# The half tile's low-weight pass made over 128 rows instead of 64

### What does this kernel compute?

```python
x0 = inputs; xk = inputs                      # (B, 39, 16)
for idx, (W, b) in enumerate(params):
    z = jnp.einsum('bhd,bkd,hks->bsd', x0, xk, W) + b[None, :, None]
    z = jax.nn.relu(z)
    if idx != n_layers - 1:
        half = z.shape[1] // 2
        xk = z[:, :half, :]                   # 64 of 128 rows go on
        direct.append(z[:, half:, :])
    else:
        direct.append(z)
...
h = jnp.maximum(h @ W_top1 + b_top1, 0.0)
h = jnp.maximum(h @ W_top2 + b_top2, 0.0)
y = h @ W_top3
```

### Which lines change?

The half tile's product of its high part with w_lo was a pass over 64 rows within s_highs, between the high passes and the passes over plow. It becomes a pass over all 128 rows within s_lows, right before the half tile's pass with w_hi; both wait for the low part. The upper 64 rows of w_lo for that tile, unused before, are set to zero on VectorE once at the start, from rows of x0_pair that hold zeros.

```diff
                     w, x = split_at(l, t), s_high[:, slot, t - a, :]
-                    if t == LAST:
-                        nc.tensor.matmul(z_ps[l][:, :], w_lo[0:HALF, w, :], x[0:HALF, :], start=False, stop=False)
-                    else:
+                    if t < LAST:
                         nc.tensor.matmul(z_ps[l][:, :], w_hi[:, w, :], x, start=(t == 0), stop=False)
                         nc.tensor.matmul(z_ps[l][:, :], w_lo[:, w, :], x, start=False, stop=False)
...
                     x = s_high[:, slot, t - a, :] if t == LAST else s_low[:, slot, t - a, :]
+
+                    if t == LAST:
+                        nc.tensor.matmul(z_ps[l][:, :], w_lo[:, split_at(l, t), :], x, start=False, stop=False)
                     last = nc.tensor.matmul(z_ps[l][:, :], w_hi[:, split_at(l, t), :], x, start=False, stop=(t == LAST))
...
             nc.vector.memset(x_shift[:, TILES0 - 1, :], 0.0)
+            zeros = x0_pair[:, 0, LAST, 0:S]
             nc.vector.memset(x0_pair[HALF:S, :, LAST, :], 0.0).then_inc(s_xz, 1)
...
                 dve.wait_ge(s_ws, 2 * l)
+                nc.vector.tensor_copy(w_lo[HALF:S, last_at, :], zeros[HALF:S, :])
                 last = nc.vector.tensor_copy(w_hi[HALF:S, last_at, :], w_hi[0:HALF, last_at, :])
```

### What did one profiled run look like?

How to read it: one execution, slowest core, us unless ns; L and a number is a source line. 1 busy time by engine, 2 the same in 40 slices (tenths; PEclk the granted TensorE clock), 3 DMA queues, 4 the chain that set the end, 5 groups by cost and what they waited for, 6 DMA issues and landing times.

```text
span 1351.2 us, 11404 instructions
## 1 busy us (share of the span) xinstructions
PE 1218.4 (90%) x3832; PEld 724.2 (54%) x3832; DVE 1095.3 (81%) x740; ACT 544.2 (40%) x575; POOL 854.9 (63%) x506
## 2 busy tenths in 40 slices
PE   0027779999999999999999999999999999999978
PEld 0014436566555656556656655565655555666546
DVE  2014669999899989998999989998999899999972
ACT  0001334444444444444444444443444444444434
POOL 6776557767676787776776767677875454552210
PEclk9997879999999999999999999999999999999989
DMA  5297398899998999899998999899999998886210
GB/s 109 31 224 185 68 210 188 188 183 179 212 193 187 200 207 192 198 199 214 196 195 184 178 207 195 188 197 206 193 199 193 219 196 187 190 188 160 58 42 1
DMA packets 203903, 234.43 MB, mean 173 GB/s; under 512 B 82818, under 2 KB 94963, under 8 KB 203844
## 3 DMA queue, kind: packets, MB, share of 16 engines
q1 hardware_dynamic: 147300, 151.41, 53.6%
q10 hardware_dynamic: 46560, 79.72, 26.5%
q0 software_dynamic: 9984, 2.58, 1.9%
HBM read 229.83 MB, written 3.81 MB: 173 GB/s over the span
## 4 chain that ended last, share of the span: by engine, by line
PE 84%; DMA 5%; POOL 3%; DVE 3%; issue 2%; ACT 1%; SPq 0%; DVEq 0%; ACTq 0%
PE z_ps L394 30%; PE z_ps L347 15%; PE z_ps L370 8%; PE z_ps L361 7%; PE z_ps L362 7%; PE z_ps L386 5%; DMA x_rep<-x_scratch 4%; PE z_ps L378 4%; PE z_ps L379 4%; POOL emb L302 3%; PE z_ps L359 2%; DVE s_low L670 1%; DVE prod L659 1%; DVE prod_ps L645 1%; POOL x_shift L310 1%
## 5 line engine op out<-in xcount | busy, mean ns | idle before, releaser
L317 POOL TENSOR_TENSOR plow<-prod,p_high 128x1024 fp32r<-128x1024 f32 x128 | 304.7, 2386 | 338.8 <-ACT p_high L505 337.5
L394 PE MATMUL z_ps<-prod,w 128*128 128x512 f32 x1024 | 460.0, 592 | 0.0
L496 ACT CAST s_high<-prod_ps 128x1536 fp32r<-128x1536 f32 (+1 forms) x192 | 249.6, 1300 | 488.1 <-DVE prod_ps L645 334.2
L659 DVE TENSOR_TENSOR prod<-x_pair,x_dup 128x2048 f32<-128x2048 f32 x192 | 438.1, 2282 | 4.0 <-DMA x_pair<-x_scratch 2.0
L645 DVE TENSOR_TENSOR prod_ps<-x_pair,x_dup 128x1536 f32<-128x1536 f32 (+1 forms) x192 | 304.2, 1584 | 78.5 <-DMA x_pair<-x_scratch 33.5
L302 POOL DMA_INDIRECT emb<-tbl,ids_all x312 | 301.8, 967 | 80.8 <-issue 73.3
L670 DVE TENSOR_TENSOR s_low<-prod_ps,s_high 128x1536 fp32r<-128x1536 f32 (+1 forms) x192 | 268.1, 1396 | 60.2 <-ACT s_high L496 60.1
L347 PE MATMUL z_ps<-x_shift,w 117*128 117x512 f32 (+1 forms) x448 | 210.3, 611 | 105.3 <-DVE x_shift L692 90.0
L394 PEld LDWEIGHTS z_ps<-prod,w 128*128 128x128 f32 x1024 | 193.7, 189 | 194.3 <-issue 184.0
L310 POOL TENSOR_TENSOR x_shift<-x_shift,x_rep 117x2048 f32<-117x2048 f32 (+1 forms) x62 | 249.5, 4028 | 22.8 <-DMA x_rep<-x_scratch 22.3
L361 PE MATMUL z_ps<-s_high,w_hi 128*128 128x512 f32 x448 | 216.1, 482 | 20.2 <-ACT s_high L496 14.4
(11 more groups left out here) (62 smaller groups left out, 535.2 us busy)
## 6 DMA issues: line engine op xcount, KB each, us to landing
x_pair<-x_scratch ACTq DMA_DIRECT2D x192, 256.0 KB, 8.9
x_pair<-x_scratch SPq DMA_DIRECT2D x96, 512.0 KB, 9.4
x_shift<-x_scratch SPq DMA_DIRECT2D x64, 546.0 KB
x_pair<-x_scratch ACTq DMA_DIRECT2D x128, 192.0 KB, 9.2
x_pair<-x_scratch SPq DMA_DIRECT2D x64, 384.0 KB, 7.8
x_shift<-x_scratch SPq DMA_DIRECT2D x32, 468.0 KB
x_pair<-x_scratch SPq DMA_DIRECT2D x64, 128.0 KB, 8.7
x_rep<-x_scratch SPq DMA_DIRECT2D x96, 78.0 KB
```

The costliest lines, as they stand in the source:

```text
L317: nc.gpsimd.tensor_tensor(plow[:, at:at + 2, :], prod[:, at:at + 2, :], p_high[:, 2 * j:2 * j + 2, :].bitcast(FP32), ALU.subtract).then_in ...
L394: last = nc.tensor.matmul(z_ps[l][:, :], w_32[:, plain_at(l, t), :], prod[:, U_SLOT[k] + t - a, :], start=False, stop=False)
L496: nc.scalar.copy(s_high[:, g % 2, 0:b - a, :], prod_ps[:, 0:b - a, :]).then_inc(s_hs, 1)
L659: nc.vector.tensor_tensor(prod[:, at:at + b - a, :], x0_pair[:, s % 2, a:b, :], x_in(l, s)[:, :].unsqueeze(1).to_broadcast([S, b - a, N]), ...
```

### How long did it take before?

| what | before |
|---|---|
| median of 3 runs | 1352.78 us (1352.43 to 1352.99) |
| the profiled execution, its own time | 1353.04 us |
| its span | 1351.2 us |
| mean granted TensorE clock | 0.982 |
| PE busy | 1218.4 us, 90% |
| PEld busy | 724.2 us, 54% |
| DVE busy | 1095.3 us, 81% |
| ACT busy | 544.2 us, 40% |
| POOL busy | 854.9 us, 63% |
| memory traffic | 234.43 MB, 173 GB/s |

### Faster or slower?

Faster: a run takes 1.4% less time than it did.

| what | before | after |
|---|---|---|
| median | 1352.88 us (4 runs) | 1333.47 us (4 runs, 1333.44 to 1334.35) |
| ratio to before | | 0.9858, 95% interval 0.9841 to 0.9875 |
| span of the profiled execution | 1351.2 us | 1331.6 us |
| mean granted TensorE clock | 0.982 | 0.983 |
| PE busy | 1218.4 us | 1196.5 us |

The kernel is 19.4 us faster. (The median of before was measured again beside the kernel after.)

The account below looks back on a forecast made before the run. TensorE was taken to bound the kernel from 200 to 1250 us. Saving 0.38 us in 64 pairs gives 24 us, 23 after the early stretch; with a few microseconds allowed for late transfers, 1331 us, 8 times in 10 between 1325 and 1342.

Parts of the forecast that it names:

- What bounds the kernel: From 200 to 1250 us TensorE's queue never runs dry, so a shorter sequence of matmuls there should shorten the kernel.
- The saving per pair: Passes around the half one: 1.76 us becomes 1.15, the moved pass costs 0.23 in s_lows; about 0.38 us saved per pair.
- Exposed loads: Around the 64-row pass on TensorE: weight loads are exposed where the row count changes to 64 and back; the change removes that.
- Little to gain from 100 to 200 us: TensorE is busy only 71 of 100 us there, so its two or three pairs give little: 23 us in all, not 24.
- What late transfers take back: DMA share is 0.95 at 198 GB/s, with some 2% less time for the same bytes; a few microseconds allowed.
- The way to a slower time: s_high buffers released 0.23 us later in s_lows pace ScalarE, VectorE, then TensorE: 15 us more, 1368 us; slower, chance 0.02.

### Why was the prediction right, and what it left out?

**The main cause is the change of the row count.** A pass over 64 rows among passes over 128 rows cost TensorE 0.4 us more than one over 128 rows, 64 times. With the moved pass made over 64 rows again in its new place, the kernel took 1352.7 us, the time of before (1352.9). With a pass over 128 rows in the old place it took 1333.4 us, the time of the change (1333.5). So the place of the pass, the other thing that the change moved, had no effect clear of the noise (the four runs with the old place spread over 5.8 us).

**What bounds the kernel: right.** The prediction said that TensorE bounds the kernel from 200 to 1250 us, since its queue never ran dry there. The lead of the changed kernel grew by 0.43 us in each pair but every eighth and the last three, which lie behind that stretch.

**The saving per pair: right in kind, sized 10% low.** The prediction read 0.38 us from the starts of a few neighbouring passes in a single pair; over whole pairs it was 0.43. Over 64 pairs that is 27.5 us instead of 24.

**Exposed loads "where the row count goes from 128 to 64 and back": right.** With two neighbouring passes over 64 rows the kernel took 1351.3 us, no more than with one (1352.7). The price is for the switch, not for the narrow pass. Loads from 128 rows to 128 were hidden: passes started 0.23 us apart with a load of 0.19 us each. Loads across the change of the row count weren't: the queue had no load in it for 0.56 and 0.36 us, and they started only with their own pass. The Trainium skill (TensorE: Matmul & The Clock Gate, "The mechanism" under Packing small matmuls) lets a weight load be pulled ahead of running matmuls when the row group doesn't conflict or when it goes to the background weight buffer. The loads from 128 rows to 128 agree with that, those across the change do not.

For a lone narrow pass among full ones this case measured 0.4 us more than for a full one. The Trainium skill says on the same page ("Why this matters for your kernels") that a single matmul of small K takes the time of a full one. Among passes over 128 rows that did not hold here.

**Little to gain from 100 to 200 us: roughly right.** The prediction took off 1 us for this stretch. The changed kernel was 2.4 us ahead after pair 3, where four pairs at 0.43 us give 1.7, so nothing was lost there. But this lead is mostly chance: the kernel with the 128-row pass in its old place was only 0.8 us ahead at that point, and the two with 64-row passes, which save nothing, were about 0.9 and 1.8 us ahead.

**What late transfers take back: the right direction, mis-sized, and from one store.** The prediction's sum held 1.2 us for it (1352.8 - 23 against 1331), from a DMA share of 0.95 and 2% less time for the same bytes. Measured were 6.4 us in six places. They don't come evenly from all the traffic. Once in eight pairs the store of the next chunk's embeddings holds SyncE's queue for 16 us, the pair loads stand behind it, and VectorE waits for them for about 4 us. Before the change TensorE was slow enough for VectorE to catch up unnoticed; after it the delay came out 28 us later as a gap of 0.5 to 0.84 us between two passes (at one of the six places two such gaps). With the same bytes, but the larger piece of the store issued some 17 us sooner, the changed kernel took 1329.7 us instead of 1333.5, and 5.6 of the 6.4 us were back. The queue was still held, now by the first pair load (12.4 us at one such place), but that load was already issued, and VectorE waited 3.2 us instead of 4.5. The whole store moved ahead in the kernel before the change won nothing (1354.5 against 1352.9 us). Whether it is the store's hold of the queue or its own traffic beside the pair loads that delays them stays open.

Together with 1.8 us at the end, 8.2 us were given back where the prediction took off 1.2 for transfers and 1 for the stretch up to 200 us. This was partly made up for by a saving put 3.5 us too low (24 us for 27.5). That 1331 us came so near to 1333.5 is in part luck: two errors against each other.

**A limit at the end that the prediction left out.** The 1.8 us in the last three pairs weren't tested. The trace shows VectorE busy for 39.35 of 40 us there and TensorE waiting three times for what it makes, 1.85 us in all, the first two times with no DMA traffic. The kernel with the store cut in two has the same three waits. It was 1.0 us shorter in the last pair because the granted clock was at its half (1.2 GHz) at another moment: passes that start 0.43 us apart in the changed kernel, around 1282 us, start 0.23 us apart in that one.

**The way to a slower time: didn't happen.** The buffers of s_high are released one pass of 0.23 us later; that was to cost 15 us if it paced TensorE. With the 128-row pass in its old place, where it doesn't delay the release, the time was the same, 1333.4 us. TensorE's new waits (1.6 us before, 4.4 after) come mostly behind the store.

### What carries over to other kernels?

Don't read the cost of a narrow matmul from its length: read the starts of the pass ahead of it and of the two behind it, and look whether its weight load started under the pass before. If a 64-row pass is alone among full ones, pad it to full rows with zeros (0.43 us saved each time here), or put the narrow passes next to each other (two neighbours cost no more than one here). When the engine that bounds the kernel gets 2% faster, look for the rare event that the others used to absorb: here a wait of 4 us once in eight pairs, free before, took back a quarter of the gain. And when a queue is held for long, look at every instruction of it by itself: cutting the store in two made the store short and the load behind it long.

### What did the runs show of the hardware?

- The switch of the row count from 128 to 64 and back, between fp32r passes of 512 columns at the full clock, cost 0.09 us on the pass ahead, 0.20 us on the narrow pass and 0.10 us on the one behind it. A second narrow pass beside the first added nothing (1351.3 against 1352.7 us). The load of the 64-row weights itself is no shorter than a full one, 0.18 against 0.19 us.
- A store of two DMAs (312 and 152 KB, in pieces of 64 bytes) kept SyncE's queue for 16 us when both were issued together, nearly all of it in the second one. Issued one at a time, 17 us apart (584.09 and 601.38), they took 0.61 and 0.38 us, but the 384 KB load issued 3.6 us behind the second one then held the queue for 12.37 us, where it took 2.84 us behind the undivided store. Over the six places it held it for 6.7 to 14.0 us. So how long a DMA holds the queue isn't told by that DMA alone.
